# A five-convolution chain with a relative-position bias: the bias left of the diagonal alone, layer 3's banks read out by two engines, and part of the rounding moved to ScalarE

**Trace summary.** How to read it: one execution, slowest core, us unless ns; L and a number is a source line. 1 busy time by engine, 2 the same in 40 slices (tenths; PEclk the granted TensorE clock), 3 DMA queues, 4 the chain that set the end, 5 groups by cost and what they waited for, 6 DMA issues and landing times.

```text
span 515.5 us, 17578 instructions; the slowest of 8 cores (513.3 to 515.5 us)
## 1 busy us (share of the span) xinstructions
PE 446.5 (87%) x8128; PEld 180.3 (35%) x8128; DVE 359.1 (70%) x496; ACT 240.3 (47%) x295; POOL 133.6 (26%) x153
## 2 busy tenths in 40 slices
PE   0025769998999998999999998999899999999994
PEld 0001223233333343434333343434333434354451
DVE  6999999999976959596959688685958403040312
ACT  4243564863491735464562819173536153425320
POOL 0001234530471109140531227110914030112000
PEclk9999779999999999999999999999999999999997
DMA  8421211100706041230506070614121120312305
GB/s 218 154 82 43 79 46 44 42 3 3 165 3 160 9 125 42 59 110 24 146 1 166 3 166 3 114 53 96 51 51 35 30 57 7 78 28 60 83 22 146
DMA packets 15626, 36.18 MB, mean 70 GB/s; under 512 B 2240, under 2 KB 3008, under 8 KB 15552
## 3 DMA queue, kind: packets, MB, share of 16 engines
q1 hardware_dynamic: 15552, 35.05, 26.8%
HBM read 18.26 MB, written 16.78 MB: 68 GB/s over the span
## 4 chain that ended last, share of the span: by engine, by line
PE 63%; DVE 23%; POOL 6%; ACT 3%; issue 3%; DMA 1%; DVEq 0%
PE psum L299 35%; PE psum L317 22%; PE psum L280 6%; POOL t L626 4%; DVE rnd L523 4%; DVE big L519 3%; DVE mag L521 3%; ACT t L430 3%; POOL t L635 2%; DVE exps L508 2%; DVE half L515 2%; DVE mag L504 2%; DVE t L558 1%; DVE half L517 1%; DVE half L510 1%
## 5 line engine op out<-in xcount | busy, mean ns | idle before, releaser
L299 PE MATMUL psum<-t,w 64*64 64x512 f32 (+1 forms) x2112 | 232.5, 585 | 5.1 <-POOL t L635 2.4
L317 PE MATMUL psum<-t,w 32*32 32x512 f32 (+2 forms) x4224 | 167.4, 601 | 10.5 <-POOL t L644 4.7
L430 ACT ACTIVATE t<-psum,b 128x1024 f32<-128x1024 f32 (+19 forms) x75 | 71.0, 1006 | 181.8 <-PE psum L317 97.4
L626 POOL TENSOR_SCALAR t<-t,cst 128x4 f32<-128x4 f32 (+2 forms) x100 | 79.5, 831 | 277.2 <-ACT t L430 277.2
L299 PEld LDWEIGHTS psum<-t,w 64*64 64x64 f32 x2112 | 78.2, 132 | 157.0 <-issue 150.4
L317 PEld LDWEIGHTS psum<-t,w 32*32 32x32 f32 x4224 | 75.6, 104 | 84.0 <-issue 53.4
L570 DVE SCALAR_TENSOR_TENSOR o<-psum,b_out,t 128x512 f32<-128x512 f32 x64 | 43.6, 744 | 87.8 <-PE psum L299 48.7
L558 DVE SCALAR_TENSOR_TENSOR t<-psum,b,t 128x512 f32<-128x512 f32 x64 | 43.5, 741 | 49.0 <-PE psum L317 43.5
L447 ACT ACTIVATE hid<-logs,ml,norm 128x256 f32<-128x256 f32 x128 | 70.4, 661 | 6.9 <-PE psum L299 6.9
L393 ACT ACTIVATE mag<-x_in 128x1032 f32<-128x1032 f32 (+1 forms) x34 | 35.0, 1030 | 55.7 <-DVE rnd L523 55.6
L299 PE MATMUL psum<-q,wq 64*64 64x512 bf16 x256 | 19.1, 411 | 42.9 <-DVE q L529 36.6
(11 more groups left out here) (33 smaller groups left out, 149.0 us busy)
## 6 DMA issues: line engine op xcount, KB each, us to landing
out<-o SPq DMA_DIRECT2D x64, 256.0 KB, 6.1
x_in<-in_x SPq DMA_DIRECT2D x28, 516.0 KB, 7.2
x_in<-in_x SPq DMA_DIRECT2D x6, 387.0 KB, 5.7
w<-in_w SPq DMA_DIRECT2D x4, 192.0 KB, 6.9
raw<-in_w SPq DMA_DIRECT2D x1, 192.0 KB, 2.8
cst<-in_const SPq DMA_DIRECT2D x1, 66.5 KB, 4.8
wm<-in_mlp SPq DMA_DIRECT2D x1, 32.0 KB, 6.9
scl<-in_scalars SPq DMA_DIRECT2D x1, 1.5 KB, 4.7
```

What stands on the lines that cost most here:

```text
L299: mm = pe.matmul(put[HALF * z:HALF * (z + 1), 2 * band + p, lo:lo + n], big_w[lanes, band, dx], cols(src, lanes, 2 * band + z), start=begi ...
L317: mm = pe.matmul(put[at:at + QUAD, 2 * band + p, lo:lo + n], small_w[lanes, band, dx], cols(src, lanes, 2 * band + z), start=begin and dx ...
L430: a = act.activation(t[l][:, slots, PITCH + at:PITCH + at + m], banks(l, i)[:, slots, off:off + m], ACT.Relu, bias=b[:, l:l + 1])
L626: a = pool.tensor_scalar(edge, edge, cst[:, keep:keep + 1], None, ALU.mult)
```

**Starting point.**

| what | us |
|---|---|
| median of three runs | 522.0 |
| the profiled execution itself | 517.38 |
| its span, slowest core | 515.5 |
| TensorE matmul busy | 446.5 (87%) |
| VectorE busy | 359.1 (70%) |
| ScalarE busy | 240.3 (47%) |
| GpSimd busy | 133.6 (26%) |
| TensorE busy in 0 to 30 / 30 to 60 / 60 to 100 / 100 to 140 | 0 / 16.8 / 33.8 / 36.8 |
| VectorE busy in the same stretches | 24.6 / 28.9 / 38.7 / 38.8 |
| ScalarE magnitude (L393) and sign (L396), mean of one | 1.03 and 1.02 |
| VectorE L519, L521, L523, mean of one | 1.18, 1.17, 1.27 |
| VectorE residual (L558) and result (L570), mean of one, 4 a chunk | 0.74 |
| bias matmuls (L280), busy in all | 39.3 |

**Task.**

```python
# x: (32, 16, 256, 256) f32; five 3x3 convolutions, 16 -> 16 channels, padding 1
xq, wq = posit_round(x, 8, 1), posit_round(W, 8, 1)   # layer 0 works on rounded values
x = conv(xq, wq) + b
x = conv(relu(conv(x, w1) + b1), w2) + b2 + x          # layer 1
x = conv(relu(conv(x, w1) + b1), w2) + b2 + x          # layer 2, other weights
rel = tril(i[:, None] - i[None, :])                    # layer 3: 0 on and right of the diagonal
pos = maximum(rel.max(-1), abs(L_multiplier * init_L))[:, None]
nd = log(abs(c * rel) + 1) / (log(abs(c * pos) + 1) + 1e-6)
h = relu(nd[..., None] * W1[0] + b1)                   # (256, 256, 32)
x = x + (h @ W2 + b2).transpose(2, 0, 1)[None]
```

**Modification.** Three parts. (1) The bias matmuls and the hidden layer cover only the columns left of the diagonal and the blocks that hold it; right of it the bias is the constant value for distance 0, which is computed once and added with `b_out` column 1 when the result is read out, so a result slot is read in two pieces. The bias matmul contracts 64 rows instead of 32, with half the number of matmuls. (2) Layer 3's banks: ScalarE reads the two slots of band 0, VectorE those of band 1. (3) The three VectorE operations that make the distance of the exponent from the middle become one ScalarE `Abs` with scale and bias; the rounding is cut in a front (clip, mask of the exponent) and a back, the front of a unit runs ahead of the back of the one before it, and the magnitude is made in place in `x_in`, which has 5 buffers instead of 4 and is freed by the rounding.

```diff
-            def bias(c, begin):
-                put = psum[:, TURN[4, c] % 2]
-                for h in range(2):
-                    for band in range(BANDS):
...
-                        for p in range(2):
-                            for z in range(2):
-                                for quad in range(2):
...
-                                    rhs = hid[lanes, c % 2, 1, 1 - h, :, ::-1] if band else hid[lanes, c % 2, 0, h]
-                                    pe.matmul(put[at:at + QUAD, 2 * band + p, :], wm[lanes, h, :], rhs,
-                                              start=begin and h == 0, stop=False, skip_group_check=True)
+            def bias(c):
+                put = psum[:, TURN[4, c] % 2].rearrange("p g (r w) -> p g r w", w=WB)
+                for band in range(BANDS):
+                    m = lower_blocks(c, band)      # band 0: HB - 4c; band 1: min(WB, HB + 4(c + 1))
+                    for p in range(2):
+                        for quad in range(SLOTS):
+                            odd = quad % 2 ^ flipped(4, band, True)
+                            lanes = slice(HALF * p, HALF * (p + 1))
+                            at = QUAD * quad
+                            rhs = hid[lanes, c % 2, band, odd, :, 0:m]
+                            if band:
+                                rhs = hid[lanes, c % 2, band, odd, :, WB - m:][:, :, ::-1]
+                            pe.matmul(put[at:at + QUAD, 2 * band + p, :, 0:m], wm[lanes, :], rhs,
+                                      start=False, stop=False, skip_group_check=True)
...
+            def sign_and_magnitude(u):
+                src, n = unit(u)
+                if u >= SBUFS:
+                    act.wait_ge(q_ready, u - SBUFS + 1)
+                act.activation(sgn[:, u % SBUFS, 0:n], src[:, 0:n], ACT.Sign).then_inc(sgn_ready, 1)
+                act.activation(src[:, 0:n], src[:, 0:n], ACT.Abs, scale=2.0).then_inc(mag_ready, 1)
+            def distance(u):
+                n = unit(u)[1]
+                act.wait_ge(exps_ready, u + 1)
+                if u >= 2:
+                    act.wait_ge(big_ready, u - 1)
+                act.activation(dist[:, u % 2, 0:n], exps[:, u % 2, 0:n], ACT.Abs, scale=0.5, bias=middle[:]
+                               ).then_inc(dist_ready, 1)
             def take_half(k):
+                if k < len(PARTS):
+                    act.wait_ge(x_landed[k % XBUFS], 16 * (k // XBUFS + 1))
+                    sign_and_magnitude(k + 1)
+                if k <= len(PARTS):
+                    distance(k)
...
-                dve.tensor_scalar(f, e, 1, 0x3F80, ALU.logical_shift_right, ALU.bitwise_and).then_inc(half_ready, 1)
...
-                dve.tensor_scalar(r, f, 0x3F80, None, ALU.bitwise_xor).then_inc(mirror_ready, 1)
...
-                dve.tensor_tensor(f, f, r, ALU.max).then_inc(dist_ready, 1)
...
             def posit_half(k):
...
+                front(k + 2)
...
+                back(k + 1, q[:, slots, at * PITCH:(at + r1 - r0) * PITCH],
+                     q[:, slots, 0:2 * PITCH] if r1 % RING_Q == 1 else None)
...
+            def evacuate_band1(i):
...
+                dve.wait_ge(conv_done[3], i + 1)
+                for off, at, m in pieces(BANK * i - PITCH, width_of(3, i), FLAT_S):
+                    a = dve.tensor_scalar(t[3][:, 2:, PITCH + at:PITCH + at + m], banks(3, i)[:, 2:, off:off + m],
+                                          b[:, 3:4], 0.0, ALU.add, ALU.max)
+                a.then_inc(read_out3_band1, 1)
...
             for s in range(3, LAST):
-                posit_of(s + 3)
+                posit_half(2 * (s + 3))
+                evacuate_band1(s - 2)
+                posit_half(2 * (s + 3) + 1)
                 residual(s - 1)
                 result(s - 3)
```

More of the change, by code:

```diff
@@ L57 @@
 XMAX = 2 * 4 * PITCH
-XBUFS = 4
+XBUFS = 5
+SBUFS = 3
 BIG, SMALL = BANDS * 2 * HALF, BANDS * 2 * QUAD
@@ L66 @@
 C_ONE, C_LEFT, C_RIGHT, C_REL, C_ROW = 0, 1, 2, 3, 5
-C_END = C_ROW + ROWS
+C_END = C_ROW + SIDE
 def order_of(s):
@@ L83, with lower_blocks @@
 TURN = {t: n for n, t in enumerate(ORDER)}
-SIGNALS = [1, 1, 1, BANDS, SLOTS]
+SIGNALS = [1, 1, 1, 1, SLOTS]
 def width_of(l, i):
     return min(BANK, FLAT - BANK * i) if l % 2 else BANK
+def lower_blocks(c, band):
+    return min(WB, HB + 4 * (c + 1)) if band else HB - 4 * c
 def flipped(l, band, after):
@@ L122, in build_program @@
         b = sb("b", [P, NCONV], F32)
-        b_out = sb("b_out", [P, 1], F32)
+        b_out = sb("b_out", [P, 2], F32)
+        flat = sb("flat", [P, 1], F32)
         cst = sb("cst", [P, C_END], F32)
-        mag = sb("mag", [P, 2, XMAX], F32)
-        sgn = sb("sgn", [P, 2, XMAX], BF16)
+        sgn = sb("sgn", [P, SBUFS, XMAX], BF16)
         big = sb("big", [P, XMAX], F32)
-        exps = sb("exps", [P, XMAX], U16)
-        half = sb("half", [P, XMAX], U16)
-        mirror = sb("mirror", [P, XMAX], U16)
+        exps = sb("exps", [P, 2, XMAX], U16)
+        dist = sb("dist", [P, 2, XMAX], U16)
         rnd = sb("rnd", [P, XMAX], BF16)
+        middle = sb("middle", [P, 1], F32)
         ml = sb("ml", [P, 3], F32)
-        wm = sb("wm", [P, 2, QUAD], F32)
+        wm = sb("wm", [P, QUAD], F32)
         scl = sb("scl", [P, 3], F32)
-        norm = sb("norm", [P, 4, ROWS], F32)
+        norm = sb("norm", [P, 4, SIDE], F32)
         absc = sb("absc", [P, 2], F32)
@@ L164, in build_program @@
         read_out = [sem(f"read_out{l}") for l in range(NCONV)]
+        read_out3_band1 = sem("read_out3_band1")
         mask_step = {l: sem(f"mask_step{l}") for l in (1, 3)}
@@ L169, in build_program @@
         out_stored = [sem(f"out_stored{n}") for n in range(SLOTS)]
-        b_out_ready = sem("b_out_ready")
+        flat_ready = sem("flat_ready")
+        flat_done = sem("flat_done")
+        b_out_step = sem("b_out_step")
         ln_step = sem("ln_step")
@@ L177, in build_program, with unit @@
         hid_ready = sem("hid_ready")
+        def unit(u):
+            if u == 0:
+                return raw[:], WCOLS
+            v = PARTS[u - 1][0]
+            return x_in[:, (u - 1) % XBUFS], 2 * PITCH * (JOBS[v][1] - JOBS[v][0])
         def rows_of(tile):
@@ L227, in _ @@
             sp.dma_start(b[:], biases).then_inc(consts_landed, 16)
+            sp.dma_start(wm[:], mlp[:, 3:]).then_inc(mlp_landed, 16)
             load(2)
@@ L259, in wait_for_banks @@
                     m, j = ORDER[TURN[l, i] - 2]
-                    if SIGNALS[m] > 1:
+                    if m == 3 and band:
+                        pe.wait_ge(read_out3_band1, j + 1)
+                    elif SIGNALS[m] > 1:
                         pe.wait_ge(read_out[m], SIGNALS[m] * j + SIGNALS[m] // BANDS * (band + 1))
@@ L323, in products @@
                 if TURN[l, i] % 2:
+                    small(True, False)
                     if l == 4:
-                        bias(i, True)
-                    small(l != 4, False)
+                        bias(i)
                     mm = large(False, True)
@@ L330, in products @@
                     if l == 4:
-                        bias(i, False)
+                        bias(i)
                     mm = small(False, True)
@@ L364, in conv @@
                         pe.wait_ge(weights_landed, 16 * (NCONV - 1))
+                        pe.wait_ge(b_out_step, 2)
                     c = min(i, CHUNKS - 1)
@@ L380, in conv @@
                     to_aligned(4, i, t_rows[3], RING_S)
+            pe.wait_ge(flat_ready, 1)
+            pe.wait_ge(mlp_landed, 16)
+            for quad in range(SLOTS):
+                mm = pe.matmul(psum[QUAD * quad:QUAD * (quad + 1), 1, 0, 0:1], wm[0:HALF, :], flat[0:HALF, :],
+                               start=True, stop=True, skip_group_check=True)
+            mm.then_inc(flat_done, 1)
             pe.wait_ge(cleared, 1)
@@ L426, in evacuate_shifted @@
                 n = width_of(l, i)
[L427 to L432, removed]
+                slots = slice(0, 2 if l == 3 else SLOTS)
+                for off, at, m in pieces(BANK * i - PITCH, n, FLAT_S):
+                    a = act.activation(t[l][:, slots, PITCH + at:PITCH + at + m], banks(l, i)[:, slots, off:off + m],
+                                       ACT.Relu, bias=b[:, l:l + 1])
+                a.then_inc(read_out[l], 1)
             def hidden(c):
@@ L442, in hidden @@
                     act.wait_ge(conv_done[4], c - 1)
[L443 to L449, removed]
+                for band in range(BANDS):
+                    m = lower_blocks(c, band)
+                    lo = WB - m if band else 0
+                    for odd in range(2):
+                        for r in range(4):
+                            i = ROWS * band + 2 * (4 * c + r) + odd
+                            at = i % ROWS + 2 * lo
+                            a = act.activation(hid[:, c % 2, band, odd, r, lo:lo + m], logs[:, band, at:at + 2 * m - 1:2],
+                                               ACT.Relu, scale=norm[:, 3, i:i + 1], bias=ml[:, 1:2])
```

(103 more changed lines are left out.)

32 lines of the change are left out of this document (4 added, 28 removed).

**After the run.** The kernel now needs 5.5% less time.

The changed kernel took 494.28 us (median of four runs, 491.94 to 496.81) against 522.03 us for the kernel before on the same chip: ratio 0.9452, 95% interval 0.9381 to 0.9522. Timed again on another occasion, beside one of the experiments, it took 491.52 us against 517.85 us, ratio 0.950 (0.9483 to 0.9517). The absolute times of the kernel before differ between the occasions (522.0, 517.6, 517.9), so kernels are compared by their ratio or difference to the kernel before of the same occasion. Runs in which the cores of one die were disturbed are left out of every ratio: here the one of 496.81 us, one of four with the bias at full width, and two of four with the rounding alone, where 502.19 and 503.03 us remain.

What follows compares the result with a forecast made beforehand. TensorE was taken to bound the kernel, busy 446.5 of 515.5 us. Terms: 15 - 2 + 2 + 4.5 + 5 - 0.3 = 24 us less, so 498 us, 489 to 509 in 8 cases of 10.

Steps and rivals of the forecast that it cites:

- The bias's term, 15 us: Bias matmuls on TensorE: from 2.29 to 1.35 us, 0.95 us less in each of 16 chunks, 15 us in all.
- 2 us taken off for the path from layer 0's eviction through magnitude, clip, rounding and residual: Full steps: VectorE's clip waits behind layer 0's eviction on ScalarE, residual ends near 269.2; 2 us lost over some ten steps.
- 2 us for layer 3's banks: Layer 3's banks read on two engines: short waits of about 2 us in all go away.
- 4.5 us sooner at the start: Start, bound by VectorE: three 16-bit operations leave each unit, 5.5 us over five units, less 1 for a clip ahead.
- 5 us from the later waits for rounding: TensorE's later waits for rounding, 7.8 us in all, shrink by about 5 us.
- ScalarE has room: ScalarE gains one pass of 1.03 us a unit and has room for it.

**Why the prediction was right, and where its steps were not.**

The forecast was 498 us against 522, within 489 to 509; measured were 494.3. The direction and the total held. Several terms did not: layer 3's was too small by a factor of almost four, those of the start were too large, and they made up for each other. That the total came within 4 us is in part luck.

**The main cause of the outcome** is the shorter full step of TensorE: between layer 0's chunks 5 and 15 a step fell from 27.94 to 26.19 us, 17.6 us over ten steps, and the end behind them became 7.5 us shorter; chunk 5 itself began at 141.9 us before and at 141.7 after. It has two sources: bias matmuls of 1.12 instead of 2.3 us a chunk (with the bias part alone the kernel was 14.0 us faster, 503.6 against 517.6), and the reading out of layer 3's banks by two engines (alone 7.6 us faster, 509.9 against 517.6). The two together gave 21.9 us of the 26.3 us that the whole change gave on that occasion, and took 2.1 us off a step, against 1.2 and 1.25 us alone. The third part, the rounding, gave the last 4.4 us: beside the other two it makes the start 8.7 us shorter, and the full steps 0.3 us longer each.

- *The bias's term, 15 us: the size near, in part by luck.* Each chunk's matmuls were to fall from 2.29 to 1.35 us; they fell to 1.12, and the bias alone brought 14.0 us: that is 19 us in 16 chunks, less what the start lost, where layer 0's chunk 5 began 3.4 us later. And the forecast priced 32 records at 37 ns each, whatever their columns. With all columns kept, 32 records took 1.95 us: 0.36 us of the fall belongs to the halved records with their larger tiles and 0.83 us to the columns.
- *2 us taken off for the path from layer 0's eviction through magnitude, clip, rounding and residual: right in mechanism, too small.* The forecast's links add up to 268.9 us, not the 269.2 it gives. The changed kernel's trace shows the path link by link, with the residual's end releasing layer 1's convolution; its waits sum to 4.0 and 4.6 us between 140 and 410 us in the two profiles of that kernel.
- *2 us for layer 3's banks: mis-sized, measured 7.6, with its loss in the start.* The steps and the end together became 14.6 us shorter, and layer 0's chunk 5 began 7.3 us later. The forecast's size is that of the waits named for ScalarE's eviction, 2.1 us in the steps. One stall had no name in the matmuls' waits, since the second band's banks were awaited while the first band's matmuls still counted as busy: 3.21 us instead of 2.40 for the same 64 records, in four steps of ten. The other had the wrong name. In the kernel before, layer 2 of one step began at 255.85 us with "1.04 <- ScalarE's eviction". Of that eviction its first matmuls need the first half alone, which had ended by 254.9 us, where the last piece begins; GpSimd's mask copy for layer 1, which they also wait for, had begun at 254.25 and lasted 1.45 us, to 255.70. In the kernel with the bias part alone the same wait, 1.53 us, carries GpSimd's name, and with the rounding part alone, which leaves the eviction as it was, it is gone. So TensorE waited 7.6 us for GpSimd in these steps, and with layer 3's reading out split all of it went.
- *4.5 us sooner at the start: mis-sized, measured 2.6.* Each unit's rounding did become 1.5 us shorter (from one unit's sum to the next 6.47 us before, 4.94 after), and three such steps, 4.3 us in all, lie ahead of the first convolution. But ahead of the first VectorE now clips a second unit and waits 2.96 us for ScalarE, which makes the sign first and then the magnitude of two units, so the first x unit's rounding reached its sum 1.7 us later (12.86 against 11.16 us). The rows of both kernels are below.
- *5 us from the later waits for rounding: the waits went, the time did not stay.* TensorE's later waits for rounding (5.5, 2.1 and 0.3 us before) are all gone in the changed kernel, and layer 0's chunk 2 began 6.1 us sooner (62.84 against 68.95 us). Chunk 3 was 4.6 us ahead, chunk 4 1.4 us, and chunk 5 0.2 us (1.6 in the second profile): waits of 3.84 and 2.49 us for the reading out of layer 3, and a lower granted clock behind them, took their place. The forecast put nothing for these. With the rounding part alone, layer 0's chunk 5 began 5.4 us sooner. With layer 3's reading out beside it this was spent again: that part alone put the same point back by 7.3 us, because VectorE's half stands in its queue behind rounding that fills the engine. The engines also hold each other up: ScalarE's eviction of layer 3 stands behind the distance, which waits for VectorE's mask of the exponent, which stands behind VectorE's own half of layer 3. TensorE waited 3.84 us at the end of this chain.
- *ScalarE has room: right for its busy time (56% of the span), wrong for its order,* as the last point shows.

The start of VectorE's sums for the first two units of x, before (start us, us):

```profile
11.16 0.96 DVE L519 SCALAR_TENSOR_TENSOR big<-half,exps 128x774 f32<-128x774 bf16 x1
...
17.63 0.97 DVE L519 SCALAR_TENSOR_TENSOR big<-half,exps 128x774 f32<-128x774 bf16 x1
```

and after, with the clip that waits ahead of them:

```profile
7.97 0.57 DVE L546 TENSOR_SCALAR x_in<-x_in 128x774 f32<-128x774 f32 x1 [2.96 <-ACT x_in L418]
...
12.86 0.97 DVE L558 SCALAR_TENSOR_TENSOR big<-dist,exps 128x774 f32<-128x774 bf16 x1
...
17.80 0.97 DVE L558 SCALAR_TENSOR_TENSOR big<-dist,exps 128x774 f32<-128x774 bf16 x1
```

The chain of mutual waits in the changed kernel's start, from its timeline:

```profile
83.39 1.75 DVE L657 RECIPROCAL norm<-norm 128x256 f32<-128x256 f32 x1
...
85.45 1.41 DVE L599 TENSOR_SCALAR t<-psum,b 128x258 f32<-128x258 f32 x2
...
87.50 0.70 DVE L549 TENSOR_SCALAR exps<-x_in 128x1032 uint16<-128x1032 uint16 x1
...
88.23 1.16 ACT L428 ACTIVATE dist<-exps,middle 128x1032 uint16<-128x1032 uint16 x1 [2.96 <-DVE exps L549]
...
89.29 1.25 ACT L463 ACTIVATE t<-psum,b 128x258 f32<-128x258 f32 x2
...
90.59 2.24 PE L334 MATMUL psum<-t,w 32*32 32x512 f32 x33 [3.84 <-ACT t L463]
```

Left open: whether taking the magnitude ahead of layer 0's eviction on ScalarE would give back the 4.6 us of waits; it wasn't tried.

**What to carry to other kernels.**

Add up gains by stage, not over the kernel: of three parts that alone gave 14.0, 15.0 and 7.6 us (36.6 in all), 26.3 were left together, because two of them removed the same stalls and one put back in the start what another had gained. Before pricing by the count of records, look at a group by its forms. Before trusting a wait's name, look whether another engine's end lies just ahead of the start (here 255.70 for 255.85), and compare equal groups of matmuls with each other, since a group that stalls inside counts as busy. When work moves to an engine with room, check what will stand behind it in that engine's queue, evictions above all.

**What the runs showed of the hardware.**

- GpSimd's small operations depend strongly on VectorE. Four mask operations on 4 to 12 elements a partition took 3.56 us while VectorE rounded and 1.18 us with the rounding part alone, where it stood idle; in the kernel before itself the same four took 1.19 us at 472.5 us, where VectorE stood idle. Over the run of the changed kernel the mean fell from 831 to 497 ns, and GpSimd's busy time from 133.6 to 89.8 us, with its masks and copies unchanged. The Trainium skill, "GPSIMD Engine Reference", section 8 (Key points), says that GpSimd shares its SBUF interfaces with VectorE and contends with VectorE instructions that have two SBUF inputs or run in a two-port mode. The trace agrees as to the contention; which of VectorE's operations cause it was not isolated here.
- Time goes with the number or the tile of matmuls beside their columns; the two were changed together here. The bias of 512 columns took 2.3 us in 64 records of 32x32 tiles and 1.95 us in 32 records of 64x32 tiles, for the same sums. The Trainium skill, "TensorEngine Tiling (Array Packing)", section Instruction Overhead, says that each matmul has a fixed overhead. The trace agrees in direction; a record of 16 columns still lasts 190 ns against 590 ns for 512.
- Fewer elements made the hidden layer slower on ScalarE: 16 activations a chunk instead of 8, with half the elements, raised their busy time from 70.4 to 89.7 us (in one chunk 5.62 us for 8 of 40 and 8 of 92 columns, 4.31 to 4.36 us for 8 of 256 before). At 128 columns each they took 105.5 us in all.
- Behind waits in the start the granted clock was often lower. Between 85 and 141 us its mean was 1.00 before, 0.92 after and 0.88 without the rounding part. There TensorE waited 2.12 us for rounding, to 112.5 us; from 114 to about 127 us the granted clock was 0.50, which is 1.2 instead of 2.4 GHz, and the wait of 5.19 us for layer 3's reading out lies inside this stretch. In the changed kernel the clock was at 0.50 from 92 to 94 and from 116 to 118 us, behind the waits of 3.84 and 2.49 us; in the kernel before a wait of 2.28 us, to 129.8 us, left it at 1.00. In the second profile of the changed kernel the mean from 100 to 140 us was 0.96 instead of 0.94, and layer 0's chunk 5 began 1.4 us sooner. The rows for TensorE alone of that stretch (us, busy, granted clock, DMA share, GB/s), before:

```profile
85.00:141.00 56.00, 52.09 (x902) 1.00 0.21 49
```

and without the rounding part:

```profile
85.00:141.00 56.00, 47.38 (x754) 0.88 0.09 19
...
115.00:120.00 5.00, 1.78 (x16) 0.50 0.01 2
```
